# Attention heads in two 64-row halves, their negated maxima split before the turn

**Profile.** One profiled execution on the slowest core, in us unless ns is written; L12 is line 12 of the kernel. 1 busy time (PEld: TensorE's weight loads), 2 busy tenths in 40 slices (PEclk: granted clock), 3 DMA queues, 4 the chain that ended last, 5 costly groups with the idle time before them and its releaser, 6 DMA issues. The chain is left out here.

```text
span 833.2 us, 16250 instructions
## 1 busy us (share of the span) xinstructions
PE 689.6 (83%) x5555; PEld 489.2 (59%) x5568; DVE 564.7 (68%) x1257; ACT 406.7 (49%) x848; POOL 419.8 (50%) x522
## 2 busy tenths in 40 slices
PE   8799999999999876999960866767789999877961
PEld 6455666666665575788850436666555665466751
DVE  4576887887888637455436879994577888735653
ACT  5346767677776601555521451101147776635530
POOL 6332534553651235777744439932443551434774
PEclk9779999999999957999995896879979999967996
DMA  6432433544642020111123100001565643010114
GB/s 175 127 89 81 122 86 93 143 107 108 148 105 41 2 52 12 51 53 55 53 77 86 20 2 1 1 1 51 127 164 125 142 119 59 2 52 20 51 55 124
DMA packets 73149, 62.07 MB, mean 74 GB/s; under 512 B 10058, under 2 KB 65034, under 8 KB 72906
## 3 DMA queue, kind: packets, MB, share of 16 engines
q1 hardware_dynamic: 69102, 52.90, 25.6%
q0 software_dynamic: 3968, 8.13, 3.1%
HBM read 34.39 MB, written 26.18 MB: 73 GB/s over the span
## 5 line engine op out<-in xcount | busy, mean ns | idle before, releaser
L626 DVE TENSOR_REDUCE self_cross_mx<-self_cross_maxP 128x2 f32<-128x512 f32 x256 | 163.1, 681 | 55.7 <-PE self_cross_maxP L720 54.7
L555 ACT ACTIVATE self_cross_prob<-self_cross_scoresP 128x512 f32<-128x512 f32 x256 | 139.7, 604 | 40.8 <-PE self_cross_scoresP L742 39.7
L720 PE MATMUL self_cross_maxP<-stackK,stackQ 96*128 96x256 bf16 x512 | 103.2, 286 | 3.8 <-DVE self_cross_mx L626 2.1
L626 DVE TENSOR_REDUCE relative_mx<-relative_maxP 128x2 f32<-128x512 f32 x128 | 82.0, 683 | 34.2 <-PE relative_maxP L720 33.8
L742 PE MATMUL self_cross_scoresP<-stackQ,stackK 98*128 98x256 bf16 x512 | 98.6, 277 | 3.0 <-DMA stackQ<-self_cross_mparts 2.8
L555 ACT ACTIVATE relative_prob<-relative_scoresP 128x512 f32<-128x512 f32 x128 | 69.8, 600 | 26.6 <-PE relative_scoresP L742 26.0
L438 POOL TENSOR_TENSOR self_cross_parts<-self_cross_qk,self_cross_parts 128x512 bf16<-128x512 f32 x15 | 17.3, 1156 | 117.2 <-ACT self_cross_parts L525 56.6
L1305 POOL DMA_INDIRECT result_rows<-ffn_y,ffn_put x62 | 61.0, 984 | 22.2 <-issue 15.9
L1300 POOL DMA_INDIRECT stackQ<-token_rows,ffn_take x62 | 60.0, 968 | 23.5 <-issue 17.4
L757 PE MATMUL self_cross_outP<-self_cross_prob,Vp 128*32 128x256 f32 x1024 | 68.6, 385 | 1.2 <-ACT self_cross_prob L555 1.1
L1531 DVE TENSOR_TENSOR ffn_hlo<-ffn_hTP,ffn_hhi 128x512 fp32r<-128x512 f32 (+1 forms) x62 | 36.5, 589 | 46.6 <-ACT ffn_hhi L1388 46.6
(11 more groups left out here) (354 smaller groups left out, 1582.1 us busy)
## 6 DMA issues: line engine op xcount, KB each, us to landing
stackQ<-part_scratch SPq DMA_DIRECT2D x48, 192.0 KB, 3.3
part_scratch<-self_cross_parts SPq DMA_DIRECT2D x32, 192.0 KB, 2.6
stackK<-part_scratch SPq DMA_DIRECT2D x32, 192.0 KB, 5.0
part_scratch<-self_cross_parts SPq DMA_DIRECT2D x32, 128.0 KB, 2.3
self_cross_raw<-experts SPq DMA_DIRECT2D x8, 512.0 KB, 3.8
ffn_late<-result_rows SPq DMA_DIRECT2D x12, 256.0 KB, 4.1
part_scratch<-relative_parts SPq DMA_DIRECT2D x16, 192.0 KB, 3.1
relative_raw<-experts SPq DMA_DIRECT2D x8, 384.0 KB, 3.5
```

The lines of the kernel that those rows point to most:

```text
L555: act.activation(prob[q % 2][:, m % QUAD, :, :].rearrange("p b c -> p (b c)"), scoresP[m % SBANKS][:, :, :].rearrange("p b c -> p (b c)"), ...
L626: dve.tensor_reduce(mx[v % 2][:, :, k:k + 1], maxP[m % 2][:, :, :], AX.X, ALU.max).then_inc(s_max, 1)
L720: ins = pe.matmul(maxP[m % 2][:, c, :], stackQ[v % STACKS][0:ROWS_MAX, k, c * P:(c + 1) * P], stackK[v % STACKS][0:ROWS_MAX, head_of(v, k) ...
```

**Timings so far.**

| what | value |
|---|---|
| time, median of 3 (range) | 838.53 us (834.06 to 838.81) |
| the profiled execution's time, its span | 834.91 us, 833.2 us |
| busy, share of the span: PE, PEld, DVE, ACT, POOL | 83%, 59%, 68%, 49%, 50% |
| mean granted TensorE clock | 0.904 of full |
| largest groups, busy: DVE maxima of both stages | 163.1 + 82.0 us |
| ACT Exp of both stages | 139.7 + 69.8 us |
| PE maxima products, PE score products | 103.2 + 51.2 us, 98.6 + 49.5 us |

**Computes.**

```python
# layer 0: self-attention, one K and V for all heads
x = x + _L0_attn_ref(_layernorm(x), Wq, Wk, Wv, Wo)
# layer 0: attention on ctx_1024, 16 heads, with biases
x = x + _L0_xattn_ref(_layernorm(x), ctx, ctx, Wq, bq, Wk, bk, Wv, bv, Wo, bo)
x = x + _L0_ffn_ref(_layernorm(x), ...)       # 8 experts, the best 2
x = x + _L1_attn_ref(_layernorm(x), ...)      # attention across batches, with a dynamic convolution
# layer 1: attention on ctx_1024 with a relative bias (i - j) * w_rel[head]
x = x + _L1_xattn_ref(_layernorm(x), ctx, ctx, w_q, w_kv, w_proj, w_rel)
x = x + _L1_ffn_ref(_layernorm(x), ...)       # 8 experts, the nearest centroid
...
scores = einsum('bhqd,bhkd->bhqk', qh, kh) / sqrt(8)
out = einsum('bhqk,bhkd->bhqd', softmax(scores), vh)
```

**Modification.**

- The stacks of queries and keys hold eight heads in partitions 0 to 63 and eight in 64 to 127 (54 rows for a maximum, 56 for scores) where they held 16 heads in 98 rows. There are four stacks instead of three.
- A new step `heads` makes one head's maximum product and an earlier head's score product in alternation, the two on opposite halves of the rows. Scores run seven heads behind instead of six.
- VectorE negates and cuts the maxima into two bf16 parts before their turn (`split`, on 128 partitions x 32), TensorE turns both parts with a bf16 identity, and ScalarE copies the result for the DMA.
- `TICK` gives each small product a place of its own; a unit's output is turned and projected one round later, in another PSUM tile.
- The key stacks are filled with ones whole, the query stacks cleared whole. The output weights come later, in rows permuted to the new order of heads. The warm-up products are fewer, and three stand after each of the first seven maxima.
- The gate of the following stage's norm (`fnorm`, `fcopy`) on scores is gone; its normalised x has tiles of its own rather than a stack's.

```diff
 ROW_REL = ROWS_QK
-ROWS_MAX = 96
-ROW_M = 96
-ROWS_ALL = 98
+ROWS_MAX = ROWS_QK + 6
+ROW_M = ROWS_MAX
+ROWS_ALL = ROW_M + 2
+HALF = 64
+HH = H // 2
 PAIRS = NQUAD // 2
 SLOT = 16
 VW = 2 * SLOT
 VCOLS = SLOT + H * VW
-STACKS = 3
+STACKS = 4
 VBUFS = 4
 SBANKS = 3
+MBANKS = 2
...
-SCORES_LAG = 6
+SCORES_LAG = 7
 WEIGHT_PIECES = 4
 
 TICK = (
     (0, "negm", -1, 0),
     (0, "read_negm", -1, 0),
-    (1, "norm", 2, 0),
-    (2, "pv", -2, 2),
-    (3, "xnt", 2, 0),
+    (0, "norm", 2, 0),
+    (1, "pv", -2, 1),
+    (2, "ont", -3, 0),
+    (2, "read_ont", -3, 0),
+    (2, "weights", 0, 0),
     (3, "load", 1, 0),
-    (5, "read_xnt", 2, 0),
-    (7, "qk", 2, 0),
-    (7, "read_qk", 2, 0),
-    (8, "weights", 0, 0),
-    (12, "weights", 0, 1),
-    (13, "weights_in", 1, 0),
-    (7, "ot", -2, 0),
-    (7, "pv", -2, 3),
-    (9, "v", 2, 0),
-    (10, "fin", -2, 0),
-    (10, "read_fin", -2, 0),
+    (4, "pv", -2, 2),
+    (5, "out", -3, 0),
+    (5, "read_out", -3, 0),
+    (5, "weights", 0, 1),
+    (6, "xnt", 2, 0),
+    (7, "read_xnt", 2, 0),
+    (8, "pv", -2, 3),
+    (9, "ot", -2, 0),
+    (9, "qk", 2, 0),
+    (10, "read_qk", 2, 0),
     (10, "stat", 3, 0),
-    (12, "read_v", 2, 0),
-    (12, "pv", -1, 0),
-    (12, "read_ont", -2, 0),
-    (13, "ont", -2, 0),
-    (15, "out", -2, 0),
-    (15, "pv", -1, 1),
-    (15, "read_out", -2, 0),
+    (11, "fin", -2, 0),
+    (11, "read_fin", -2, 0),
+    (13, "pv", -1, 0),
+    (14, "v", 2, 0),
+    (14, "weights_in", 1, 0),
+    (15, "split", 0, 0),
+    (15, "read_v", 2, 0),
 )
...
-WARM_THIRD = 58
-WARM_LOADS = 40
+WARM_THIRD = 44
+WARM_LOADS = 24
+WARM_MAXIMA = 3
...
+def head_at(k):
+
+    return HH * (k % 2) + QUAD * (k // HH) + 2 * (k % QUAD // 2) + k // QUAD % 2
+
+
+def group_at(k):
+
+    return 2 * (k % 2) + k % QUAD // 2
+
+
+def max_head_at(k):
+
+    return HH * (k % 2) + k // 2
+
+
+def rows_of(head, count):
+
+    return slice(HALF * (head // HH), HALF * (head // HH) + count)
...
-    for t in range(n + 2):
+    for t in range(n + 3):
         for h in range(H):
             m = H * (t - 1) + h - SCORES_LAG
             add("scores", m // H, m % H)
             add("max", t, h)
+            out.append(("heads", t, h))
+            if t == 0 and h < SCORES_LAG:
+                add("warm", 2, WARM_MAXIMA)
...
-            rows = stackK[i][ROW_M:ROWS_ALL, :, :].rearrange("p h q -> p (h q)").bitcast(F32)
-            eng.memset(rows, ONES_BF16).then_inc(done, 1)
+            eng.memset(stackK[i][:, :, :].rearrange("p h q -> p (h q)").bitcast(F32), ONES_BF16).then_inc(done, 1)
...
                 for half in range(2):
-                    lo = half * H // 2
-                    sp.dma_start(stackQ[v % STACKS][0:ROWS_QK, lo:lo + H // 2, :],
-                                 scratch[v % 2, 0].rearrange("s (d h) q -> (s d) h q", h=H)[:, lo:lo + H // 2, :])\
+                    lo = half * HH
+                    at = half * HALF
+                    sp.dma_start(stackQ[v % STACKS][at:at + ROWS_QK, :, :],
+                                 scratch[v % 2, 0].rearrange("s (d h) q -> (s d) h q", h=H)[:, lo:lo + HH, :])\
                         .then_inc(s_load[half], 16)
-                    if layer(v)["mqa"]:
-                        nk = 1 - half
-                    else:
-                        nk = H // 2
-                    if nk:
-                        sp.dma_start(stackK[v % STACKS][0:ROWS_QK, lo:lo + nk, :],
-                                     scratch[v % 2, 1].rearrange("s (d h) q -> (s d) h q", h=H)[:, lo:lo + nk, :])\
-                            .then_inc(s_load[half], 16)
+                    nk = 1 if layer(v)["mqa"] else HH
+                    sp.dma_start(stackK[v % STACKS][at:at + ROWS_QK, 0:nk, :],
+                                 scratch[v % 2, 1].rearrange("s (d h) q -> (s d) h q", h=H)[:, lo:lo + nk, :])\
+                        .then_inc(s_load[half], 16)
...
-                    sp.wait_ge(s_mlo, v + 1)
+                    sp.wait_ge(s_mparts, v + 1)
                     for c in range(2):
-                        sp.dma_start(stackQ[v % STACKS][ROW_M + c:ROW_M + c + 1, :, :], mparts[:, c, :])\
+                        sp.dma_start(stackQ[v % STACKS][ROW_M + c:HALF + ROW_M + c + 1:HALF, :, :], mparts[H * c:H * c + H, :])\
                             .then_inc(s_mrows, 16)
...
+                elif kind == "read_negm":
+                    act.wait_ge(s_negm_mm, v + 1)
+                    if v >= 1:
+                        act.wait_ge(s_mrows, 32 * v)
+                    act.activation(mparts[:, :], miscA[0:2 * H, 0:S], ACT.Copy).then_inc(s_mparts, 1)
...
+                    at = max_head_at(k)
+                    dve.tensor_reduce(mx[v % 2][:, :, at:at + 1], maxP[m % MBANKS][:, :, :], AX.X, ALU.max).then_inc(s_max, 1)
+                elif kind == "split":
+                    dve.wait_ge(s_max, H * (v + 1))
                     if v >= 1:
-                        dve.wait_ge(s_mrows, 32 * v)
-                    dve.tensor_scalar(mparts[:, 0, :], miscA[0:H, 0:S], -1.0, None, ALU.mult).then_inc(s_mhi, 1)
+                        dve.wait_ge(s_negm_mm, v)
+                    dve.tensor_scalar(mcut[:, :, 0, :], mx[v % 2][:, :, :], -1.0, None, ALU.mult).then_inc(s_mhi, 1)
                     dve.wait_ge(s_mhi, v + 1)
-                    dve.scalar_tensor_tensor(out=mparts[:, 1, :], in0=miscA[0:H, 0:S], scalar=-1.0,
-                                             in1=mparts[:, 0, :], op0=ALU.mult, op1=ALU.subtract).then_inc(s_mlo, 1)
+                    dve.scalar_tensor_tensor(out=mcut[:, :, 1, :], in0=mx[v % 2][:, :, :], scalar=-1.0,
+                                             in1=mcut[:, :, 0, :], op0=ALU.mult, op1=ALU.subtract).then_inc(s_mlo, 1)
...
+            def max_half(m, c):
+                v, k = divmod(m, H)
+                h = max_head_at(k)
+                rows = rows_of(h, ROWS_MAX)
+                return pe.matmul(maxP[m % MBANKS][:, c, :], stackQ[v % STACKS][rows, h % HH, c * P:(c + 1) * P],
+                                 stackK[v % STACKS][rows, keys_of(v, h), :], start=True, stop=True)
+
+            def scores_half(m, c):
+                v, k = divmod(m, H)
+                h = head_at(k)
+                rows = rows_of(h, ROWS_ALL)
+                return pe.matmul(scoresP[m % SBANKS][:, c, :], stackK[v % STACKS][rows, keys_of(v, h), c * P:(c + 1) * P],
+                                 stackQ[v % STACKS][rows, h % HH, :], start=True, stop=True)
...
-                elif kind == "max":
-                    m = H * v + k
-                    if k == 0:
-                        pe.wait_ge(s_load[0], loaded(v, 0))
-                    if k == H // 2:
-                        pe.wait_ge(s_load[1], loaded(v, 1))
-                    if m >= 2:
-                        pe.wait_ge(s_max, m - 1)
-                    for c in range(HALVES):
-                        ins = pe.matmul(maxP[m % 2][:, c, :], stackQ[v % STACKS][0:ROWS_MAX, k, c * P:(c + 1) * P],
-                                        stackK[v % STACKS][0:ROWS_MAX, head_of(v, k), :], start=True, stop=True)
-                    ins.then_inc(s_max_mm, 1)
+                elif kind == "heads":
+                    ahead = H * v + k if v < n else None
+                    behind = H * (v - 1) + k - SCORES_LAG
+                    if not 0 <= behind < H * n:
+                        behind = None
+                    if ahead is not None:
+                        if k < 2:
+                            pe.wait_ge(s_load[k], loaded(v))
+                        if ahead >= MBANKS:
+                            pe.wait_ge(s_max, ahead - MBANKS + 1)
+                        max_half(ahead, 0)
+                    if behind is not None:
+                        if behind % H == 0:
+                            if ahead is not None:
+                                max_half(ahead, 1).then_inc(s_max_mm, 1)
+                            pe.wait_ge(s_mrows, 32 * (behind // H + 1))
+                        if behind >= SBANKS:
+                            pe.wait_ge(s_exp, behind - SBANKS + 1)
+                        scores_half(behind, 0)
+                    if ahead is not None and (behind is None or behind % H):
+                        max_half(ahead, 1).then_inc(s_max_mm, 1)
+                    if behind is not None:
+                        scores_half(behind, 1).then_inc(s_scores, 1)
                 elif kind == "negm":
-                    pe.wait_ge(s_max, H * (v + 1))
+                    pe.wait_ge(s_mlo, v + 1)
+                    pe.wait_ge(s_ident16, 1)
 
                     if v >= 2:
-                        pe.wait_ge(s_onT, v - 1)
+                        pe.wait_ge(s_on, v - 1)
                     else:
                         pe.wait_ge(s_xnT, min(v + 3, n))
                     for c in range(HALVES):
-                        ins = pe.transpose(miscA[0:H, c * P:(c + 1) * P], mx[v % 2][:, c, :], ident[:, :])
```

(123 more changed lines are left out.)

51 lines of the change are left out of this document (22 added, 29 removed).

**Outcome.** New time over old: 1.0547, so slower.

The changed kernel takes 881.36 us (median of 4, 878.0 to 889.1) against 838.67 us: a ratio of 1.0547 (95% interval 1.0508 to 1.0586), slower by 5.5%. Of the two profiled executions the span went from 833.2 to 877.7 us, and the mean granted TensorE clock from 0.904 to 0.866.

A forecast was written before the change was run, and what follows sets the result against it. TensorE sets the pace before, VectorE after: 10.7 us busy plus 1.3 us idle make a round of about 12.0 us, saving 1.9 us over some 22 rounds, 42 us; 796 us predicted, 8 in 10 between 773 and 832.

The forecast's parts named there:

- VectorE's busy time per round: Attention rounds: VectorE binds after the change, busy 11.4 us per round before, of which 10.7 us stay.
- 1.3 us of idling behind the P·V groups: Attention rounds: VectorE, with two maxima banks, still idles behind the 1 us P·V groups; 1.3 us added per round.
- Start and drain: Start and drain, together with the added loads, were put at zero cost.
- the halves work side by side: Maximum and score products on opposite 64-row halves: if they overlap, a TensorE round falls to about 10.4 us.
- the 0.23 that was forecast: TensorE, maximum and score product of one head: about 0.23 us instead of 0.45 if the halves overlap.
- not 3.5: TensorE's work per round of 16 heads: 3.5 us less if the halves work side by side.
- 13.88 us from one pair of P·V groups: Length of one batch's round of 16 heads, from one P·V group to the same group a round later.
- the 42 us forecast: Total saving: a round of about 12.0 us saves 1.9 us, over some 22 of the 24 rounds.
- The small operations on the maxima: VectorE's two small operations on the maxima, 0.4 us each, shrink or go to ScalarE.
- The strongest way to slower: Halves do not overlap and half/whole changes empty the array: round grows 1.1 us, kernel near 865 us; slower 0.10.
- priced at 0.16 us: TensorE: one emptying of the array costs the overlap of a pair with what follows, 0.39 - 0.23 = 0.16 us.

**Why the prediction was wrong.**

It forecast 796 us (773 to 832), faster; measured were 881 us, 5.5% slower. The direction failed in one step, the waits, and several sizes were off with it.

- **The main cause: waits in VectorE's queue, which the prediction did not price.** It took VectorE's busy time per round, added 1.3 us of idling behind the P·V groups, and called the result the new round. But the new list of places put two things at the seam of two rounds that VectorE and TensorE, working in order, both stand at. First, VectorE cuts the sixteen maxima into two parts before TensorE may turn them, and TensorE waits for that: 22.9 us in self_cross. Second, the norm of a later unit, now at place 0, needs GpSimd's inverse root, which is computed at place 10 behind the cut of q and k (now place 10, before place 7) and came 1.55 us late in the seven rounds from 143 us on. In four of them the late norm then ran beside GpSimd's work on the experts' weights and took 2.5 us instead of 0.6; these rounds took 20.4 to 21.6 us, the other three 17.0 or 17.1. Meanwhile both maxima banks are full, and TensorE waits 29.0 us in self_cross for the reductions (2.1 us before); the scores wait too, since one list orders both products. With the turn moved two places on and the statistics moved ahead of the cut, and nothing else changed, the kernel took 837.67 us instead of 881.36, level with the kernel before (ratio 1.0019 to its 835.2 us in that series). Either move alone gave 866.78 us (the statistics) and 863.12 us (the turn): while one wait was left, the granted clock still fell for part of the stage (0.92 to 0.94 against 1.00 with both). How much of the 44 us is the waiting and how much the lower clock behind it, the runs do not separate.
- **Start and drain were put at zero; the drains cost 14 us.** From the last turn of maxima to the last score, self_cross went from 14.7 to 21.0 us and relative from 18.8 to 26.6 us; with the two moves they still took 17.9 and 24.4 us. A unit's output is now projected one round later, so the next stage's norm of it comes later, and TensorE stands at its turns ahead of the last scores, 6.0 us at once in relative. With these turns put behind the last scores, on top of both moves, the drains took 14.0 and 13.9 us and the kernel 825.46 us (ratio 0.988); about 6 us came back behind the last score of relative.
- **That the halves work side by side was right; the price was not.** A maximum and a score product start together, and with both on the same half the kernel took 973.82 us. But a head costs 0.31 us and not the 0.23 that was forecast, and a small product between heads costs more: the value projection took 0.44 us to the next product before (239.66 to 240.10) and takes 0.65 us (236.88 to 237.53). TensorE's work in a round went from 15.39 to 13.36 us, 2.0 us less, not 3.5.

Rounds of the kernel before (span, busy TensorE, its weight loads, VectorE, ScalarE, GpSimd, granted clock, DMA share, GB/s):
```profile
200.30:215.80 15.50, 15.39 (x152) 9.64 (x150) 12.78 (x27) 11.40 (x24) 8.03 (x13) 1.00 0.58 132
```
of the changed kernel:
```profile
202.20:219.20 17.00, 13.36 (x150) 6.26 (x150) 13.22 (x28) 12.14 (x25) 8.07 (x12) 1.00 0.51 125
219.20:239.70 20.50, 14.88 (x150) 6.80 (x150) 15.31 (x28) 12.14 (x25) 8.11 (x13) 0.92 0.34 80
```
and of the kernel with both moves:
```profile
176.40:191.90 15.50, 13.53 (x155) 6.35 (x152) 13.88 (x28) 11.81 (x25) 9.10 (x13) 1.00 0.54 139
```

- **The round was read off an untypical one.** The prediction took 13.88 us from one pair of P·V groups, in one of the last two rounds of maxima, which carry no projections; the rounds of self_cross took 15.4 us on average (231.5 us for 15). VectorE's share of a round was therefore 12.78 us and not 11.4, and with both moves it is 13.88 of 15.5 us where the prediction had 10.7: that is why the 42 us forecast (1.9 us in each of 22 rounds) do not appear even without the waits. VectorE has become the pace of self_cross, as was said, but at nearly the old length of a round, 15.0 us on average.
- **The small operations on the maxima did not shrink.** The prediction took 0.7 us a round off VectorE for them. The two new operations on 128 x 32 take 0.18 and 0.19 us when GpSimd is idle, but 0.27 and 0.66 us beside GpSimd's cut of q and k and the bias; the two they replace took 0.40 and 0.41 us. With both moves they take 0.81 and 0.57 us on average between 100 and 260 us (count, busy us, mean ns, idle before):

```profile
L683 DVE TENSOR_SCALAR self_cross_mcut<-self_cross_mx 128x32 bf16<-128x32 f32 x10 | 8.1, 811 | 0.3
...
L685 DVE SCALAR_TENSOR_TENSOR self_cross_mcut<-self_cross_mx,self_cross_mcut 128x32 bf16<-128x32 f32 x10 | 5.7, 571 | 0.3
```

- **The strongest way to slower was named wrongly.** It was said to be halves that do not overlap, and an emptying of the array at each change between half and whole. The halves do overlap; such a change, priced at 0.16 us, goes with about 0.2 us more for a small group, as the value projection shows, and that only ate part of the gain.

What was not tried: whether the rounds become shorter when GpSimd's work is kept off VectorE's small operations.

**What to carry to other kernels.**

Before an engine is relieved, list for each engine the first thing it waits for after every moved step, in queue order: busy shares say what an engine can do, and the order of its queue what it will do. A value that crosses three engines (statistics, inverse root, norm) needs its producer ahead of long work in the producer's own queue, not just an early place for its consumer. Take the length of a round from the distance between its first and last start divided by the rounds, not from one pair.

**What the runs showed of the hardware.**

Three of VectorE's operations from SBUF to SBUF stretch while GpSimd works. The two that cut the maxima do, as told above; the norm's pair took 0.60 us, and 2.50 us where GpSimd's two operations of 1.04 and 1.26 us ran over it. The reductions, which read PSUM, kept their mean length (681 ns before, 685 ns after, between 200 and 280 us). The Trainium skill, SBUF — State Buffer, Who interferes with whom, says that some VectorE operations and GpSimd exclude each other for a whole instruction; the trace fits this, since the 2.50 us end just as GpSimd's second operation has (261.34 and 261.26 us).

The 64-row halves overlap in full at the start (236.56 us for both products of a pair). The Trainium skill, TensorEngine Tiling (Array Packing), Key Properties, says that tiles work in parallel and that a change of mode drains the engine; the trace agrees with the first, and the 0.65 us of a projection that took 0.44 us fit the second.

With both products on one half, TensorE was busy 22.45 of 24.00 us and yet was granted 0.64 of its clock, partly the lower of its two levels (1.2 and 2.4 GHz); with 96 and 98 rows of the array it was busy 15.39 of 15.50 us at 1.00. Why the products on one half went with the lower clock these runs do not show.
